# Picked queries in strips of 32, all W43 products ahead of the six halves of U, opening and drain reordered

## The edit

1. `picked_queries`: each product with 128 weight columns becomes four with 32 columns, one for each head, written to four strips of the partitions. `by_feature` in the opening is cut in the same way.
2. `context_rows`: `ctxT` is stored with its 20 picks per tile set into strips of 32 (the gaps zeroed once), and the 12 products with 20 weight columns become three with 128.
3. In a pass, all of `twice_mapped(nxt)` comes ahead of all three `probable_rows(b, c)`, and their six halves lie in six banks (4, 5, 7, 1, 2, 3), so they wait on the takes of W43 instead of on each other's. ScalarE's takes follow the same order.
4. In a pass, `xt(nxt)` moves ahead of `keys(b, (2,))` and `nf(a)` behind it.
5. Opening: `xt(0)` behind the W43 weight products, `xt(1)` partly ahead of `fn_t(0)`, `v_weights` later. Drain: keys ahead of `spread` and `fn_t`, a fourth `up` product of the MLP ahead of the MLP's own list, two `gelu` and the first split taken earlier.

```diff
-        ctxT = sb("ctxT", [P, C, GB * K])
+        ctxT = sb("ctxT", [P, C, T, S])
...
-        W2_AHEAD, UP_AHEAD = 6, 3
+        W2_AHEAD, UP_AHEAD, GELU_AHEAD = 6, 4, 2
...
+            U_APART = (4, 5, 7, 1, 2, 3)
...
@@ scalar, both @@
-                            v43_take(nxt, (0,))
-                            u_rows_take(b, 0)
-                            v43_take(nxt, (1,))
-                            u_rows_take(b, 1)
-                            v43_take(nxt, (2, 3))
-                            u_rows_take(b, 2)
+                            v43_take(nxt, range(T))
+                            u_rows_take(b, 0, banks=U_APART)
+                            u_rows_take(b, 1, banks=U_APART)
+                            u_rows_take(b, 2, banks=U_APART)
...
@@ tensor, picked_queries @@
-                                mm = nc.tensor.matmul(w.bank[Q_BANK][:, m * GB * K:(m + 1) * GB * K], WQ[:, c, tile(m)],
-                                                      selT[:, c, :, 0:PICKS], start=(c == 0), stop=(c == C - 1))
+                                for j in range(HC):
+                                    h = m * HC + j
+                                    mm = nc.tensor.matmul(w.bank[Q_BANK][j * DH:(j + 1) * DH, m * GB * K:(m + 1) * GB * K],
+                                                          WQ[:, c, h * DH:(h + 1) * DH], selT[:, c, :, 0:PICKS],
+                                                          start=(c == 0), stop=(c == C - 1))
...
@@ tensor, probable_rows @@
-                        if c == 1:
+                        if c == 1 and nxt is None:
                             pe.wait_ge(q["u_rows_taken"], g * 6 + 1)
-                        if c == 2:
+                        if c == 1 and nxt is not None:
+                            pe.wait_ge(q["v43_taken"], nxt * T + 2)
+                        if c == 2 and nxt is None:
                             pe.wait_ge(q["u_rows_taken"], g * 6 + 3)
+                        if c == 2 and nxt is not None:
+                            pe.wait_ge(q["v43_taken"], nxt * T + T)
...
@@ tensor, context_rows @@
-                            for t in range(T):
-                                mm = nc.tensor.matmul(w.bank[POOL_BANK][t * S:t * S + PICKS, 0:D], ctxT[:, c, t * PICKS:(t + 1) * PICKS], WO[:, c, :],
-                                                      start=False, stop=(c == C - 1), skip_group_check=True)
+                            mm = nc.tensor.matmul(w.bank[POOL_BANK][:, 0:D], ctxT[:, c, :, :], WO[:, c, :],
+                                                  start=False, stop=(c == C - 1), skip_group_check=True)
...
@@ tensor, both @@
-                            keys(b, (1,), late=lambda: nf_inputs(a))
+                            keys(b, (1,))
+                            xt(nxt)
+                            keys(b, (2,), late=lambda: nf_inputs(a))
                             nf(a)
-                            xt(nxt)
-                            keys(b, (2,))
...
-                            twice_mapped(nxt, (0,))
-                            probable_rows(b, 0)
-                            twice_mapped(nxt, (1,))
-                            probable_rows(b, 1)
-                            twice_mapped(nxt, (2, 3))
-                            probable_rows(b, 2)
+                            twice_mapped(nxt, range(T))
+                            probable_rows(b, 0, nxt=nxt)
+                            probable_rows(b, 1, nxt=nxt)
+                            probable_rows(b, 2, nxt=nxt)
...
@@ tensor, drain @@
                         prob_t(a, final)
+                        up(pe, 0, 0, 1, True)
                         for c in range(C):
                             probable_rows(a, c, final)
-                        up(pe, 0, 0, 1, True)
+                        up(pe, 0, 0, 2, True)
                         contexts(a, final)
+                        up(pe, 0, 0, 3, True)
                         context_rows(a, final)
                         scatter(a, final)
-                        up(pe, 0, 0, 2, True)
...
@@ tensor, opening @@
-                        xt(0, first=True)
                         pe.wait_ge(q["u_step"], 2)
...
                         mm.then_inc(q["w43_mm"], 1)
+                        xt(0, first=True)
...
+                        xt(1, cs=(0, 1))
                         fn_t(0)
                         nf_inputs(0)
                         nf(0)
-                        xt(1)
+                        xt(1, cs=(2,))
```

More of the change, by code:

```diff
@@ L388, in mlp_gpsimd, with gelu @@
             mlp_groups(pool, group)
+        def gelu(act, g, m, first):
+            act.wait_ge(mlp["h_mm"], g * FC + m + 1)
+            if not first or m >= R3:
+                act.wait_ge(mlp["h_lo"], g * FC + m - R3 + 1)
+            nc.scalar.activation(hid_f[:, m % R3, :], bank[4 + m % 2][:, :], ACT.Gelu,
+                                 bias=hb[:, m:m + 1]).then_inc(mlp["gelu_done"], 1)
         def mlp_scalar(act):
@@ L392, in group @@
                 for m in range(FC):
[L393 to L398, removed]
+                    if not first or m >= GELU_AHEAD:
+                        gelu(act, g, m, first)
                     if not last and TURN_AT <= m < TURN_AT + C:
@@ L651, in _, with xt_take @@
                 def _(act):
-                    def xt_take(g):
-                        for c in range(C):
+                    def xt_take(g, cs=range(C)):
+                        for c in cs:
                             act.wait_ge(q["xt_mm"], g * 3 + c + 1)
@@ L658, in xt_take @@
                             nc.scalar.copy(xt_f[:, c, :], bank[XT_BANK[c]][:, :]).then_inc(q["xt_taken"], 1)
+                        if C - 1 not in cs:
+                            return
                         act.wait_ge(q["xt_hi"], g * 3 + C)
@@ L753, in st_take, with u_rows_take @@
                         nc.scalar.copy(scatT[:, :], st_out(w, early)).then_inc(q["st_taken"], 1)
-                    def u_rows_take(g, c, w=usual):
+                    def u_rows_take(g, c, w=usual, banks=U_BANK):
                         act.wait_ge(q["u_rows_mm"], g * 3 + c + 1)
                         for i in range(2):
-                            src = w.bank[U_BANK[2 * c + i]][:, 0:T * H * K].rearrange("p (t h k) -> p t h k", t=T, h=H)
+                            src = w.bank[banks[2 * c + i]][:, 0:T * H * K].rearrange("p (t h k) -> p t h k", t=T, h=H)
                             dst = U[:, c, :, :, :].rearrange("p h (t i) k -> p i t h k", i=2)[:, i]
@@ L764, in ctx_take @@
                         act.wait_ge(q["ctx_mm"], g + 1)
-                        nc.scalar.copy(ctxT[:, :, :], w.bank[CTX_BANK][:, 0:C * GB * K].rearrange("p (c n) -> p c n", c=C))\
+                        nc.scalar.copy(ctxT[:, :, :, 0:PICKS], w.bank[CTX_BANK][:, 0:C * GB * K].rearrange("p (c t k) -> p c t k", c=C, t=T))\
                             .then_inc(q["ctx_taken"], 1)
@@ L786, in both @@
                             k_take(b, (1,))
-                        if a is not None:
-                            nf_take(a)
                         if nxt is not None:
@@ L792, in both @@
                             k_take(b, (2,))
+                        if a is not None:
+                            nf_take(a)
+                        if b is not None:
                             sel_rows_take(b)
@@ L803, in both @@
                         if nxt is not None:
-                            v43_take(nxt, (0,))
+                            v43_take(nxt, range(T))
                         if b is not None:
-                            u_rows_take(b, 0)
-                        if nxt is not None:
-                            v43_take(nxt, (1,))
-                        if b is not None:
-                            u_rows_take(b, 1)
-                        if nxt is not None:
-                            v43_take(nxt, (2, 3))
-                        if b is not None:
-                            u_rows_take(b, 2)
+                            u_rows_take(b, 0, banks=U_APART)
+                            u_rows_take(b, 1, banks=U_APART)
+                            u_rows_take(b, 2, banks=U_APART)
                             ctx_take(b)
@@ L830, in drain @@
                         z_exp(b)
+                        k_take(b, (0,))
                         fn_take(a)
-                        k_take(b, (0,))
                         nf_take(a)
@@ L867, in drain @@
                         pt_take(a, final)
+                        gelu(act, 0, 0, True)
                         for c in range(C):
                             u_rows_take(a, c, final)
+                        gelu(act, 0, 1, True)
                         ctx_take(a, final)
@@ L898, in opening @@
                         high(W43T, "w43_mm", "w43_hi", 4)
+                        t_take(0, range(C))
                         act.wait_ge(q["small_loaded"], SMALL)
                         act.wait_ge(q["kvm_loaded"], 48)
```

(49 more changed lines are left out.)

## What the kernel has to compute

```python
# graph layer, on the normalised x
q = x @ W1.T + b1;  k = x @ W2.T + b2
att = einsum('bnd,bmd->bnm', q, k) / 28.0
fusion_att = softmax(where(mask0, NEG, softmax(att) * prior))
g_x1 = einsum('bnm,bmd->bnd', fusion_att, x) @ W3.T + b3
g_x2 = einsum('bnm,bmd->bnd', softmax(where(mask1, NEG, att)), g_x1) @ W4.T + b4
x = x + g_x1 + g_x2
# routed layer, 12 heads of 32, on the normalised x
normed = ln(hidden_states)
scores = sigmoid(normed @ Wr + br)
idx = top_k(-scores, 10)                       # 10 of 64 rows are attended
ctx = softmax(q @ kk.T / sqrt(32)) @ v         # needed only for the picked rows
attn_out = ctx @ Wo + bo
mix_out = (normed + scores[..., None] * pooled) @ Wm + bm
h = hidden_states + where(picked, attn_out, mix_out)
out = h + gelu(ln(h) @ W1 + bf1) @ W2 + bf2
x = x + out
```

## Baseline

| what | value |
|---|---|
| time, median of 3 runs | 1781.16 us (1780.7 to 1781.44) |
| the profiled execution: its time | 1778.11 us |
| the profiled execution: its span | 1776.3 us |
| TensorE busy | 1753.3 us, 99% of the span |
| VectorE busy | 1133.7 us, 64% |
| ScalarE busy | 653.8 us, 37% |
| one steady pass, 400.00 to 455.60 us: TensorE, VectorE, ScalarE busy | 55.48, 44.47, 27.34 us |
| 0 to 40 us (opening): TensorE busy | 35.48 us |
| 870 to 930 us and 930 to 1000 us (end of the passes, drain): TensorE busy | 54.09 and 63.75 us |
| 1000 to 1776 us (MLP): TensorE busy | 773.26 us |
| granted TensorE clock, 150 us to the end | 1.00 |

### Profiler output for the unedited kernel

The page is one execution under the profiler, slowest core; times in us unless marked ns, Lnnn a source line. Parts: engine busy times, 40 slices in busy tenths (PEclk is TensorE's granted clock), DMA queues, the critical chain, the costliest instruction groups (busy, mean ns, idle before and its releaser), DMA issues.

```text
span 1776.3 us, 34355 instructions
## 1 busy us (share of the span) xinstructions
PE 1753.3 (99%) x13401; PEld 1496.4 (84%) x13401; DVE 1133.7 (64%) x2742; ACT 653.8 (37%) x1271; POOL 70.3 (4%) x68
## 2 busy tenths in 40 slices
PE   8999999999999999999998999999999999999999
PEld 7787887878878788787767999899999999899998
DVE  5788878778777787777786454445445445444443
ACT  3554544445444454444453222222222222122221
POOL 2000000000000000000000000000000000000000
PEclk9999999999999999999999999999999999999999
DMA  6111111101111011111321101111110111111100
GB/s 173 40 40 37 39 56 38 56 35 38 56 38 56 35 38 56 38 56 36 125 73 54 54 19 47 42 53 53 53 53 23 47 35 53 53 53 53 39 33 18
DMA packets 66839, 88.84 MB, mean 50 GB/s; under 512 B 12066, under 2 KB 66340, under 8 KB 66788
## 3 DMA queue, kind: packets, MB, share of 16 engines
q1 hardware_dynamic: 64880, 87.63, 14.7%
q0 software_dynamic: 560, 0.29, 0.1%
q10 hardware_dynamic: 1348, 0.21, 0.1%
HBM read 50.37 MB, written 37.75 MB: 50 GB/s over the span
## 4 chain that ended last, share of the span: by engine, by line
PE 93%; ACT 4%; DVE 2%; issue 1%; POOL 0%; DVEq 0%; ACTq 0%; POOLq 0%
PE bank L1420 28%; PE bank L461 23%; PE bank L319 23%; PE bank L1611 3%; PE bank L1515 2%; PE bank L1640 2%; PE bank L1588 2%; PE bank L1577 2%; PE bank L1472 1%; PE bank L1622 1%; ACT xt_f L658 1%; PE bank L307 1%; PE bank L1528 1%; ACT xt L657 1%; ACT kT L730 1%; PE bank L1648 1%
## 5 line engine op out<-in xcount | busy, mean ns | idle before, releaser
L461 PE MATMUL bank<-w2s,hid 128*128 128x384 f32 x2304 | 436.9, 337 | 0.0
L461 PEld LDWEIGHTS bank<-w2s,hid 128*128 128x128 f32 x2304 | 404.5, 188 | 13.4 <-issue 0.2
L397 ACT ACTIVATE kT<-bank,hb 128x512 f32<-128x512 f32 x192 | 132.1, 689 | 627.1 <-PE bank L319 627.1
L332 DVE CAST hid<-kT 128x512 fp32r<-128x512 f32 x192 | 82.0, 427 | 414.1 <-ACT kT L397 414.1
L319 PE MATMUL bank<-nht,w1s 128*128 128x512 f32 x864 | 216.4, 395 | 2.1 <-DVE nht L298 2.1
L319 PEld LDWEIGHTS bank<-nht,w1s 128*128 128x128 f32 x864 | 160.6, 188 | 32.6 <-DVE nht L298 2.3
L319 PE MATMUL bank<-wk,w1s 128*128 128x512 f32 x576 | 149.5, 394 | 0.0
L334 DVE TENSOR_TENSOR hid<-kT,hid 128x512 fp32r<-128x512 f32 x192 | 133.0, 693 | 6.6
L319 PEld LDWEIGHTS bank<-wk,w1s 128*128 128x128 f32 x576 | 106.6, 187 | 17.5
L1420 PE MATMUL bank<-w3t,xt 128*128 128x384 f32 x576 | 116.6, 347 | 0.0
L1420 PEld LDWEIGHTS bank<-w3t,xt 128*128 128x128 f32 x576 | 98.1, 188 | 18.3 <-issue 16.5
(11 more groups left out here) (288 smaller groups left out, 2355.0 us busy)
## 6 DMA issues: line engine op xcount, KB each, us to landing
x_in<-in_x SPq DMA_DIRECT2D x16, 768.0 KB, 4.7
x_scratch<-x SPq DMA_DIRECT2D x16, 768.0 KB, 3.5
x<-x_scratch SPq DMA_DIRECT2D x16, 768.0 KB, 6.1
h_scratch<-y_sb SPq DMA_DIRECT2D x15, 768.0 KB, 3.5
hid<-h_scratch SPq DMA_DIRECT2D x15, 768.0 KB, 4.5
out<-y_sb SPq DMA_DIRECT2D x15, 768.0 KB, 3.6
w_raw<-in_L_ffn_W SPq DMA_DIRECT2D x3, 768.0 KB, 9.0
w_raw<-in_L_ffn_W SPq DMA_DIRECT2D x4, 576.0 KB, 12.3
```

The lines of the kernel that those rows point to most:

```text
L332: nc.vector.tensor_copy(HID[0][:, m % R3, :], hid_f[:, m % R3, :]).then_inc(mlp["h_hi"], 1)
L397: nc.scalar.activation(hid_f[:, m % R3, :], bank[4 + m % 2][:, :], ACT.Gelu, bias=hb[:, m:m + 1]).then_inc(mlp["gelu_done"], 1)
L461: mm = nc.tensor.matmul(bank[t][:, 0:D], HID[a][:, k % R3, ts], W2S[b][:, k, :], start=(k == 0 and i == 0), stop=(k == FC - 1 and i == 2))
```

## A guess before measuring

TensorE, busy for 99% of the span, was taken as the bound. Passes 18 us, drain groups 1.6, opening 4 and filled idle time 3 were summed to 27 us, giving 1755 us, 8 times in 10 between 1747 and 1766.

## Measured

New time over old: 0.984, so faster.

| | before | after |
|---|---|---|
| time, median | 1781.3 us (1780.7 to 1782.9, 4 runs) | 1752.99 us (1752.59 to 1753.32, 4 runs) |
| the profiled execution: its time / its span | 1778.11 / 1776.3 us | 1753.13 / 1751.3 us |

The ratio is 0.984, with a 95% interval of 0.9828 to 0.9852: 28.3 us less by the medians.

The account below looks back on a forecast made before the run.

Parts of the forecast that it names:

- a steady pass 1.3 us shorter: Steady passes: shorter picked queries, context rows and W43 products save 1.3 us a pass, 18 us over 14 passes.
- Picked queries, 0.7 us a pass: Picked queries in each pass: 2.24 us in nine wide products becomes the contexts step's narrow form at 1.45, saving 0.7 us.
- Context rows, 0.1 us: Context rows in each pass: three rounds of 384 columns stay, so 0.1 of their 2.13 us is saved.
- W43 in one block, 0.5 us: W43 products in each pass: running as one block saves at least 0.38 us, counted as 0.5.
- keys, nf and xt reordered: Reordered steps in each pass: no gain counted; moved nf and xt appear only in the slower case, as a second wait.
- The copies of U are covered by the att products, by under half a microsecond: ScalarE's copies of U end about 1.1 us after the last probable rows; att products, about 1.5 us, cover that.
- the way to the other side that the forecast priced at 1785 us: Passes: late copies and a second wait ahead of x1 add 1.6 us each; about 1785 us; slower by over 0.2%: 0.02.
- The opening, 4 us: Opening: the 2.90 us wait for x falls away and two by-feature products shrink by about a microsecond; 4 us counted.
- The drain, 3 us of waits filled and 1.6 us of shorter steps: Drain: 3 of some 12 us TensorE idle (870 to 1000 us) filled, plus 1.6 us from its two groups' shorter steps.
- The MLP, left out as unchanged: The MLP's own stage: the forecast's sum has no term for it.

## Looking back

### Why the prediction was right, and where it missed

The forecast was 1755 us, from a steady pass 1.3 us shorter, an opening 4 us and a drain 4.6 us shorter. The time came out at 1752.99 us. The total is right, in part because errors on both sides cancelled: the passes gained more than was counted, and the ends less.

**The main cause.** TensorE is busy for 99% of the span, and its list got shorter in the 14 passes: 55.60 to 53.76 us each. That is 25.6 us in all, against 25.0 by which the two traces differ as a whole. Two things did it. First, the nine products of the picked queries with 128 weight columns became 36 of 32 columns, in four strips of the array: 2.03 to 1.39 us. In the wide form a record started every 113 ns, in strips every 19 ns, so four took 77 ns. With the wide form put back alone the kernel took 1762.0 us, 9.0 more. Why four narrow ones take less than one wide one isn't settled: the weight loads run through the step in both forms, with about 190 ns recorded for one of 128 columns and 110 for one of 32. Second, steps that use the same tile of the array (all of its 128x128, 64 of its rows, or strips of its columns) now stand together, and at a change of the tile the weight loads stop for a while. With one W43 block put back between the probable rows, and no wait added, the stretch of the two steps grew by 0.37 us a pass and the kernel by 5.6 us, to 1758.6. The Trainium skill, TensorEngine Tiling (Array Packing), Tiling Modes, says that changing the tiling mode, and not just the tile, drains the engine; the trace agrees, with a gap of about 0.25 us in the weight loads at each entry into the 64-row tiles of the probable rows and 0.37 us for a way there and back. It is the tile and not the number format that costs: with the context rows put back to strips, in the same format, a pass took 0.34 us more.

- *Picked queries, 0.7 us a pass:* measured 0.64. The contexts step, with its 36 narrow products of 80 moving columns in 1.45 us, was the right row to price them by; they take 1.45 us now.
- *Context rows, 0.1 us:* this is a term that was mis-sized, measured 0.35. Counting rounds of 384 columns was right for the step alone, which is 2.10 us long against 2.13, but it left out what the step does to its neighbours: between two full-array blocks, four strips cost two changes of tile. With the narrow form put back alone a pass took 0.34 us more; in the drain, where a strip product follows anyway, it took nothing more. The kernel took 1755.75 us, only 2.8 us more, since the MLP was 1.9 us shorter with the packed buffer (below).
- *W43 in one block, 0.5 us:* mis-sized too, measured 0.77. The W43 products alone shrank from 6.92 to 6.53 us from start to start. The rest, 3.25 to 2.87 us, is on the other side of the same changes, in the probable rows, which the forecast had at no gain.
- *keys, nf and xt reordered:* counted at nothing, measured 0.14 us. nf, with its tiles of 64 rows and columns, now stands next to the gather's strips and no longer between two full-array steps, one change of tile less. No run tried this alone.
- *The copies of U are covered by the att products, by under half a microsecond:* right. ScalarE's six copies end at 455.41 us and contexts starts at 455.71, without a wait. So the way to the other side that the forecast priced at 1785 us, late copies and a second wait ahead of x1, did not arise. That the six banks are needed was not said in the forecast and is large: with the same order but U in three banks, TensorE waits 0.69 and 0.66 us a pass for copies, a pass takes 55.63 us and the kernel 1779.5, within 0.2% of before. The regrouping pays only because the banks take its waits away.
- *The opening, 4 us:* measured 2.5 to the first block of the mixing products (wmr), with a spread: in six other builds with the same opening that block started at 89.98 to 92.05 us, which makes 1.9 to 3.9 us against the one trace of before. The wait of 2.90 us for x went, but in its place TensorE waits 1.25 us for the low part of WA (the remainder that `split` multiplies apart) and 1.92 us ahead of the W43 weight products, and these take 8.95 us at a clock of 0.50 to 0.57 (22 to 28 us) instead of 6.12. The two by-feature products shrank from 2.07 to 0.78 us each, into those waits. By the first matmul of queries only 0.55 us was left; the rest came where the transposes of the second group (xt) fill the wait for FN; behind that wait the granted clock had been 0.59 and 0.55 from 64 to 68 us before, and was 1.00 there after.
- *The drain, 3 us of waits filled and 1.6 us of shorter steps:* this step failed, and had the wrong sign: 1.2 us were lost. TensorE's waits of 0.4 us and more in it add up to 12.2 us before and 11.1 after. The shorter steps brought nothing either, since the steps behind the picked queries wait for VectorE: from the start of the picked queries to that of the logits the last two groups took 4.10 and 5.46 us before, 4.27 and 5.75 after. The forecast took it that up products (of the MLP's first map), placed earlier, fill waits. But the one that had stood behind the last scatter hid the wait for VectorE's merge, and without it TensorE stood still for 2.14 us and ran on at half its clock, with 7.91 us for 36 products that took 6.3 before. With the fourth up moved behind the scatter alone, the drain took 2.5 us less and the kernel 1749.98 us. Up to 1.0 us more went in the last group's logits, which took 3.00 us instead of 1.99, at a granted clock of 0.50 to 0.77 (902 to 906 us), behind a wait of 1.70 us that had been 1.11 before. That wait isn't the whole reason: in two other builds the logits took 1.99 us behind the same 1.70.
- *The MLP, left out as unchanged:* it took 1.95 us more, with the same products; it did so in every build that has gaps in ctxT.

### What to carry to other kernels

In a kernel bound by TensorE, price a small step together with its neighbours: order the list so that products of one tile shape stand together, and widen a strip step that lies between full-array steps even if its own time stays. Before regrouping, count the banks: what the interleaving hid, the takes of the results, must be hidden by more banks instead. A shorter step pays only where nothing behind it waits for another engine: the same strips were worth 0.64 us in each pass and nothing in the drain. And where a filler product is moved ahead, look at what it had been hiding in its old place.

### What the runs showed of the hardware that was not expected

- A change of the tile of the array cost 0.34 us for a way there and back at the context rows and 0.37 to 0.39 at the probable rows. It is seen in the weight loads, not as idle time of the matmuls, whose rows touch. A change from float32r to float32 in the full array cost nothing that shows: nine float32r products took 1.68 us ahead of float32 transposes and 1.67 ahead of float32r products.
- The form of one small buffer moved the time of a stage that doesn't use it. From the fifth up to the end of the span, before took 812.7 us and the kernel after with ctxT packed 812.8; with gaps in ctxT it was 814.6 to 814.7 us in all six builds: the kernel after, with queries wide (946.62 to 1761.3), with one W43 block between (946.05 to 1760.7), with U in three banks (963.24 to 1777.9), with the fourth up last (934.67 to 1749.3) and with one block between and no wait (940.54 to 1755.2). The mean of the down products is 337 and 338 ns without gaps and 339 to 340 with. The gaps make the buffer 576 bytes a partition larger and may so move those behind it; that this is the reason is an argument, not shown.
- A wait of 2.12 us in the drain of before was followed by products at a granted clock of 1.00, one of 2.14 us after by a clock of 0.50. In before TensorE had been busy for 1.51 and 2.00 us of the two stretches of 2 us ahead (930 to 934 us) and then for 0.07 of 2.00; in after for 1.35 and 0.59 of 2.00 (924 to 928 us). The fall came in all six builds with that wait. Why the wait of before left the clock alone is not settled.
